# The transposes of the normalised tokens: by DMA on the SyncE queue in place of TensorE, PSUM and ACT

### Which function is being tuned?

```python
x = _layernorm(x + _L0_attn_ref(x, W_q, W_k, W_v, W_o), axis=-1)
x = _layernorm(x + _L0_ffn_ref(x, W0, bias0, W1, bias1), axis=-1)

def _L0_ffn_ref(x, W0, bias0, W1, bias1):
    X = x.reshape(-1, H).astype(jnp.float16)
    D = jnp.dot(X.astype(jnp.float32), W0.T) + bias0
    D = jax.nn.gelu(D, approximate=False).astype(jnp.float16)
    E = jnp.dot(D.astype(jnp.float32), W1.T) + bias1
    return E.astype(jnp.float16).reshape(B, L, H)
```

### What was edited?

The identity matrix, the transposes on TensorE and the copies on ACT go. SyncE's queue waits for each normalised tile, issues 16 DMA transposes of 128x128 bf16 from `xbf` straight to `x1T`, and each tile has a semaphore that they raise. The feed-forward block waits for the semaphores of its four tiles; VectorE waits for tile t - 2 before it writes a buffer of `xbf` again. The load of `b1b` follows the transposes on the same queue.

```diff
+    d_tr = [sem(f"d_tr{i}") for i in range(NT)]
...
-        def transposes(t):
-            e.wait_ge(x_bf, t + 1)
-            if t:
-                e.wait_ge(x1ev, 2 * t)
-            else:
-                e.wait_ge(d_id, 16)
-            for dc in range(DC):
-                mm = T.transpose(PTB[:, dc * 128:(dc + 1) * 128], xbf[t % 2][:, dc * 128:(dc + 1) * 128], idn.ap())
-                if dc % 8 == 7:
-                    mm.then_inc(x_tr, 1)
-
         for j in range(2 * NT):
             wo_tile(j)
             if j == 0:
                 den(NU - 1)
-            if j > NT:
-                transposes(j - NT - 1)
...
             if cp == 0:
-                e.wait_ge(x1ev, 8 * (hq + 1))
+                for t in range(4 * hq, 4 * hq + 4):
+                    e.wait_ge(d_tr[t], 16 * DC)
...
-            if gi == 0:
-                transposes(NT - 1)
...
-        def evac(t):
-            for k in range(2):
-                e.wait_ge(x_tr, 2 * t + k + 1)
-                SC.activation(x1T[:, 8 * k:8 * k + 8, t * 128:(t + 1) * 128],
-                              PTB[:, k * 1024:(k + 1) * 1024].rearrange("p (a c) -> p a c", c=128),
-                              AF.Copy).then_inc(x1ev, 1)
...
-            if t:
-                evac(t - 1)
...
-            if gi == 0:
-                evac(NT - 1)
...
                 if t >= 2:
-                    e.wait_ge(x_tr, 2 * (t - 1))
+                    e.wait_ge(d_tr[t - 2], 16 * DC)
                 DV.tensor_scalar(xbf[t % 2].ap(), r[t].ap(), mv[:, t, 0:1], rstd[:, t:t + 1],
                                  ALU.subtract, ALU.mult).then_inc(x_bf, 1)
...
+        for t in range(NT):
+            e.wait_ge(x_bf, t + 1)
+            for dc in range(DC):
+                SY.dma_start_transpose(out=x1T[:, dc, t * 128:(t + 1) * 128],
+                                       in_=xbf[t % 2][:, dc * 128:(dc + 1) * 128]).then_inc(d_tr[t], 16)
         e.wait_ge(wo_mm, 2 * NT)
         SY.dma_start(out=b1b.ap(), in_=b1f.partition_broadcast(128)).then_inc(d_b1, 16)
```

More of the change, by code:

```diff
@@ L49, in build_program @@
     stabd = nc.dram_tensor("stab", [128, S], BF16, kind="ExternalInput").ap()
-    idnd = nc.dram_tensor("idn", [128, 128], BF16, kind="ExternalInput").ap()
     out = nc.dram_tensor("out", [Q, D], F32, kind="ExternalOutput").ap()
     PT = [nc.alloc_psum_tensor(f"ps{i}", [128, 1024], F32) for i in range(4)]
-    PTB = PT[3].bitcast(BF16)
     def bank(i):
@@ L60, in build_program @@
     ones = nc.alloc_sbuf_tensor("ones", [128, 128], BF16)
-    idn = nc.alloc_sbuf_tensor("idn_sb", [128, 128], BF16)
     eps = nc.alloc_sbuf_tensor("eps", [128, 1], F32)
@@ L110, in build_program @@
     consts = sem("consts")
-    d_id, d_b0, d_b1, d_ct = sem("d_id"), sem("d_b0"), sem("d_b1"), sem("d_ct")
+    d_b0, d_b1, d_ct = sem("d_b0"), sem("d_b1"), sem("d_ct")
+    d_tr = [sem(f"d_tr{i}") for i in range(NT)]
     CH0 = [(0, 1), (1, 1)] + [(i, 2) for i in range(2, DC, 2)]
@@ L127, in build_program @@
     a_ln, a_rstd, ln_nm, x_bf = sem("a_ln"), sem("a_rstd"), sem("ln_nm"), sem("x_bf")
-    x_tr, x1ev, r1n, b1a = sem("x_tr"), sem("x1ev"), sem("r1n"), sem("b1a")
+    r1n, b1a = sem("r1n"), sem("b1a")
     f1_mm, gelu, f2_mm, f2_add = sem("f1_mm"), sem("gelu"), sem("f2_mm"), sem("f2_add")
@@ L564, in sp @@
         SY = nc.sync
-        SY.dma_start(out=idn.ap(), in_=idnd).then_inc(d_id, 16)
         SY.dma_start(out=b0fm.ap(), in_=b0f).then_inc(d_b0, 16)
@@ L625, in prep_shared @@
     sh["b1f"] = np.ascontiguousarray(b1.reshape(1, D)).astype(np.float32)
-    sh["idn"] = np.eye(128, dtype=np.float32).astype(ml_dtypes.bfloat16)
     return sh
```

### What did one profiled run look like?

The page is one execution under the profiler, slowest core; times in us unless marked ns, Lnnn a source line. Parts: engine busy times, 40 slices in busy tenths (PEclk is TensorE's granted clock), DMA queues, the critical chain, the costliest instruction groups (busy, mean ns, idle before and its releaser), DMA issues.

```text
span 1521.1 us, 18180 instructions; the slowest of 8 cores (1517.3 to 1521.1 us)
## 1 busy us (share of the span) xinstructions
PE 1480.1 (97%) x6912; PEld 670.4 (44%) x6912; DVE 585.8 (39%) x626; ACT 427.4 (28%) x475; POOL 154.2 (10%) x219
## 2 busy tenths in 40 slices
PE   5799999999999999999999999999999999999997
PEld 2344444444444445444444444444444444444443
DVE  0234888888888535203103003013013013022057
ACT  0010888888888305510010110110100100100122
POOL 7000011000000100560100100100100101001000
PEclk9999999999999999999999999999999999999999
DMA  9960443111012960552670760850940930921413
GB/s 137 165 101 0 84 70 57 28 29 26 17 43 61 215 112 1 105 101 45 95 127 1 112 110 0 127 94 1 145 77 0 163 59 12 169 41 28 84 73 149
DMA packets 42388, 116.58 MB, mean 77 GB/s; under 512 B 4032, under 2 KB 16320, under 8 KB 41152
## 3 DMA queue, kind: packets, MB, share of 16 engines
q0 software_dynamic: 38128, 96.48, 39.8%
q1 hardware_dynamic: 4176, 18.94, 3.4%
HBM read 203.49 MB, written 8.39 MB: 139 GB/s over the span
## 4 chain that ended last, share of the span: by engine, by line
PE 92%; DVE 2%; DMA 2%; POOL 1%; issue 1%; ACT 1%; DVEq 0%; ACTq 0%; POOLq 0%
PE ps L319 26%; PE ps L303 25%; PE ps L190 7%; PE ps L255 7%; PE ps L205 7%; PE ps L229 7%; PE ps L290 4%; PE ps L147 3%; PE ps L151 3%; DMA wks<-wk 2%; PE ps L214 2%; DVE r L504 1%; DVE stt L471 1%; PE ps L266 0%; POOL xq L519 0%
## 5 line engine op out<-in xcount | busy, mean ns | idle before, releaser
L319 PE MATMUL ps<-w1s,dg 128*128 128x512 bf16 x2048 | 444.3, 379 | 1.1 <-DVE r L504 0.9
L504 DVE TENSOR_TENSOR r<-r,ps 128x1024 f32<-128x1024 f32 x128 | 156.2, 1220 | 692.8 <-PE ps L319 692.8
L303 PE MATMUL ps<-x1T,w0s 128*128 128x512 bf16 x1792 | 387.9, 379 | 0.0
L319 PEld LDWEIGHTS ps<-w1s,dg 128*128 128x128 bf16 x2048 | 199.9, 98 | 244.2 <-issue 3.9
L336 ACT ACTIVATE P<-ps 128x1024 bf16<-128x1024 f32 x256 | 261.1, 1023 | 66.5 <-PE ps L205 60.0
L303 PEld LDWEIGHTS ps<-x1T,w0s 128*128 128x128 bf16 x1792 | 175.3, 98 | 211.4
L382 ACT ACTIVATE dg<-ps,b0fm 128x1024 bf16<-128x1024 f32 x56 | 62.4, 1114 | 711.6 <-PE ps L303 711.6
L205 PE MATMUL ps<-qr,kv 128*128 128x512 bf16 x512 | 152.1, 379 | 1.7 <-ACT P L336 1.4
L229 PE MATMUL ps<-P,kv 128*128 128x512 bf16 x512 | 152.3, 379 | 0.7 <-ACT P L336 0.7
L190 PE MATMUL ps<-xq,wqs 128*128 128x512 bf16 x512 | 149.8, 379 | 0.0
L205 PEld LDWEIGHTS ps<-qr,kv 128*128 128x128 bf16 x512 | 49.6, 98 | 63.9 <-issue 5.6
(11 more groups left out here) (58 smaller groups left out, 733.4 us busy)
## 6 DMA issues: line engine op xcount, KB each, us to landing
w0s<-w POOLq DMA_DIRECT2D x64, 512.0 KB, 14.2
w1s<-w POOLq DMA_DIRECT2D x64, 512.0 KB, 17.9
wqs<-wq POOLq DMA_DIRECT2D x16, 512.0 KB, 5.6
r<-xn SPq DMA_DIRECT2D x8, 1024.0 KB, 8.6
out<-r SPq DMA_DIRECT2D x16, 512.0 KB, 3.0
xo<-xT POOLq DMA_DIRECT2D x8, 512.0 KB, 57.2
woA<-wo POOLq DMA_DIRECT2D x16, 256.0 KB, 6.4
woB<-wo POOLq DMA_DIRECT2D x8, 512.0 KB, 19.0
```

Of the source, the lines that this page charges most:

```text
L303: mm = T.matmul(bank(2 * (c % 2) + hq), w0s[c][:, dc, :], x1T[:, dc, hq * B:(hq + 1) * B], start=dc == 0, stop=dc == DC - 1)
L319: mm = T.matmul(bank(4 + 2 * dh + nb), dg[c][:, t * 128:(t + 1) * 128], w1s[c][:, o:o + B], start=c == 0, stop=c == NCK - 1)
L504: DV.tensor_add(half, half, PT[2 + dh].ap()).then_inc(f2_add, 1)
```

### How long did it take before?

| | |
|---|---|
| median time, 3 runs | 1522.95 us |
| time of the profiled execution | 1522.66 us |
| its span, slowest core | 1521.1 us (cores: 1517.3 to 1521.1) |
| TensorE (PE) busy | 1480.1 us, 97% |
| VectorE (DVE) / ScalarE (ACT) busy | 585.8 us, 39% / 427.4 us, 28% |
| granted TensorE clock, cores of die 0 / die 1 | 0.995 / 0.996 |
| first feed-forward block (L290), start of first and last matmul | 623.2 us, 679.1 us |
| copies to `x1T` (L353), 560 to 700 us | 16, 15.4 us busy |
| share of the DMA engines, 574 to 623 us / 623 to 651 us | 0.00 / 0.97 |

### What was predicted before the run?

TensorE, 97% busy, was taken to bound the kernel. 128 transposes at 1.2 us from 574 us land at 728 us, so TensorE starts the first feed-forward block's second half 77 us later: about 1600 us, range 1513 to 1660.

### Did it help?

Slower: a run takes 6.5% more time than it did.

The changed kernel takes 1623.02 us (median of 4 runs) against 1522.95 us; the ratio is 1.0653 (95% interval 1.0638 to 1.0669), so it is slower by about 100 us. Executions in which the cores of one die or of both ran at a lower granted clock than usual (one of these 4, at 1800.07 us) are left out of the ratios here and of the times given for the experiments.

The account below looks back on a forecast made before the run.

Parts of the forecast that it names:

- The direction: Whole kernel: slower by over 2% had chance 0.65, within 2% 0.34, faster by over 2% 0.01.
- the rate at which the transfers must land to stay hidden: SyncE's queue: all 128 transposes landed before the first feed-forward block's second half, near 643 us, leaving 69 / 128 = 0.54 us each.
- the likeliest price: Each 32 KB DMA transpose on SyncE's queue: 1.2 us, between nearly nothing with perfect overlap and 1.8 us fully in series.
- second sum: Whole kernel, with the Trainium skill's 1309 ns for each DMA transpose: about 1615 us.
- The reason given for the price: Transposes on SyncE's queue: strided ones overlap less well than plain copies, and the last tiles meet weight loads; hence 1.2 us.
- The size: Whole kernel: TensorE starts the first feed-forward block's second half 77 us later than before, giving about 1600 us.
- the 154 us from the first issue to the last landing: SyncE's queue: 128 transposes at 1.2 us each, the last landing at 574 + 154 = 728 us.
- a start 1.6 us earlier than assumed: SyncE's queue: the transposes can start when the first normalised tile is written, at 574.1 us.
- the meeting with the weight loads: Last tiles' transfers: they meet weight loads that hold the transfer engines 0.97 busy from 623 to 651 us.
- VectorE and the projection: Double buffer of normalised tiles: it stops VectorE and through it the projection, but those waits end before the last transfer.
- The saving: TensorE: removing its transposes saves at most 8.4 us, 0.6% of 1522.95; if all transfers hide, 1514.5 us.

### Why was the prediction right, and where its size was off?

**The main cause.** Each of the 128 DMA transposes holds SyncE's queue 1.234 us, and they go one after another, 1.275 us apart where nothing disturbs them: the queue is held without a break for 174.6 us, from 572.5 us on, and the last tile lands at 748.2 us, where TensorE, by the trace of the kernel before and without its own transposes, would have wanted it at about 643. This is shown without any transposing: with two plain copies in place of each transpose, 0.597 us each, the queue was held 174.05 us and the kernel took 1622.2 and 1625.8 us, ratio 1.066, the changed kernel's time. With the same bytes in 8 plain copies of a whole tile the loss was gone (ratio 0.9997). So a queue held that long is enough for the whole loss, and what held it were instructions in series: the transfer engines were only 0.12 busy from 600 to 650 us, and for plain copies the number of instructions counts, not the bytes.

**The direction: right.** The prediction compared the rate at which the transfers must land to stay hidden, 0.54 us each, with the nearest transfer of that size, and put the likeliest price at 1.2 us, above the limit. Measured were 1.275 us from one to the next. The Trainium skill (VectorE: DVE Perf Modes, "The three transpose paths") gives 1309 ns for a 128x128 transpose by DMA; the trace comes close with 1.234 us of the queue for each, while 2.3 us pass until it has landed. The prediction's second sum, by that figure, was about 1615 us, nearer to the measured 1623 than its own 1600.

**The reason given for the price: wrong.** The 1.2 us were two thirds of the 1.8 us that a plain 32 KB load took to land, because strided transposes should overlap less well than plain copies. From issue to landing they do overlap: at 2.3 us to landing and 1.275 us between issues, about two are under way. What does not overlap is the holding of the queue, which the prediction did not have, so that 1.2 came so near to 1.275 was luck. The time that one instruction holds it is the same for plain copies of 16, 32 and 512 KB (0.597, 0.602 and 0.594 us), so the number of instructions is what counts there, and the transposing form costs about twice as much for one. Whether a transpose of a whole tile in one instruction would also keep its price was not tried. The Trainium skill (DMA: Bandwidth & Descriptors, "Rules for kernel authors") advises to join small transfers into large ones and counts those under 64 KB as mostly overhead; the runs agree, 128 copies of 32 KB costing 1544.96 us and 8 of 512 KB 1521.5 to 1524.0 us.

**The size: 23 us short.** The term that was mis-sized is the 154 us from the first issue to the last landing. In its place came 127 x 1.275 = 161.9 us of undisturbed issues, 9.2 us more where 12 issues, from 650.71 to 675.17 us, met the weight loads, 2.3 us more in single longer issues elsewhere (the last issue started 173.4 us after the first), and 2.3 us until the last landed: 175.7 us, from a start 1.6 us earlier than assumed. That is 20.1 us of the 23. The prediction named the meeting with the weight loads but gave it no price of its own. Plain copies show it alone: with 128 of them, and the loads held back until they were done, the queue was held 85.2 us in place of 99.3, and the kernel took 1532.4 and 1533.4 us in place of 1545.0.

**The clock: not in the prediction, about 2 us.** In the last wait, from 730 to 748 us, TensorE had next to no matmul, and the mean granted clock was 0.57. From 748.3 to 752 us, when the matmuls had begun again, its granted clock was still 0.50, the lower level (1.2 GHz), and from 756 us on it was 1.00. The 128 matmuls behind this wait took 30.04 us, against 27.8 us for as many at full clock (2.4 GHz) with one plain copy for each whole tile. The other slow matmuls of this part came before a later wait and cost nothing.

**VectorE and the projection: right.** The prediction said that the waits through the double buffer end before the last transfer. They do: VectorE writes the last tile at 707.0 us, and the last transfer lands at 748.2. In the trace TensorE waits 59.6 us for VectorE's additions and only 18.3 us for the last tile, so the list of waits points at VectorE. A third buffer, tried with the 256 plain copies at the same pace, took the waits for the additions from 58.0 to 10.7 us and those for transferred tiles from 19.7 to 76.2 us, and the kernel took 1620.7 to 1621.9 us, as before within the intervals. The wait that ends last is the one that counts, and which one that is depends on the pace: with 128 plain copies, 0.645 us apart, and the weight loads held back, TensorE waited for no transferred tile in this part, and by the trace what was left of the loss (1532.4 and 1533.4 us) came through the double buffer.

**The saving: right, 8.4 us at most.** It is real but small: with eight whole-tile plain copies and the weight loads held back, so that TensorE no longer waited here, the kernel ran at 0.9953 of the time before (0.9937 to 0.9970), about 7 us less. With the weight loads where they were, the last tile took 27.2 us to land in place of 3.9 or less, TensorE waited 5.2 us for it and ran 2.2 us slower behind the wait, and the saving was lost (ratio 0.9997).

### What carries over to other kernels?

Count the instructions on a DMA queue and multiply by the time that one holds it: if the sum is over the time until the consumer comes, the transfers bind even though the transfer engines look idle. Send small blocks as one large instruction where its form allows it (the gain is shown here for plain copies alone), and look at which loads of other queues start beside the last of them. When a list of waits spreads a loss over several causes, take one away and see whether the time moves or only the name of the wait.

### What did the runs show of the hardware that was not expected?

- The time for which a plain DMA held SyncE's queue was the same at three sizes: 0.597 us for 16 KB, 0.602 for 32 KB, 0.594 for 512 KB. The Trainium skill (DMA: Bandwidth & Descriptors, "Issuing engines are not separate DMA queues") calls the time to initiate a DMA usually small beside the DMA itself; here it was 0.60 of 1.9 us to landing for 32 KB, and for 128 in a row it was what counted.
- Issuing itself slows down while another queue fills the transfer engines. Beside the weight loads of GpSimd's queue single plain copies held SyncE's queue up to 4.81 us and transposes up to 5.38 us; with those loads held back no plain copy held it over 1.61 us. With one plain copy for each whole tile and the weight loads where they were, the bias load behind the copies held it 22.45 us in place of 0.52:

```profile
623.98 22.45 SPq L554 DMA_DIRECT2D b1b<-b1f  x1
```
